# High and low value parts side by side in one stationary operand of the first attention

## The edit

The high and low values of a head now lie side by side in one stationary operand, 32 columns of its 128 (16 high, 16 low). Each head then has four value products instead of six; the product of low values and low probabilities is now among them. Heads form three groups of four, each in a bank of its own, so the row sums, the finish and the projection come three times, on 128 partitions; the projection weight is loaded with each row twice, by 12 transfers, which adds the two halves. Values are copied in six pieces per engine instead of four, the zeroed value buffer is half as large, and the zeroing of `xparts` moves behind the layer norm. The queries added at the end are the split ones, which already lie in the 32-row layout. Finish and projection of the groups have new places in the order. Score products stay as they were.

```diff
-VCOLS = 2 * TT * HEADS0 * 128
-ZERO_EARLY = 4096
-N_ZERO = ZERO_EARLY // 1024 + (VCOLS - ZERO_EARLY) // 256
+N_ZERO = TT * HEADS0 * 128 // 1024
+QUADS = HEADS0 // 4
...
-        pT0 = parts[:, 2 * VP:2 * VP + 4 * TT * TOK].rearrange("p (a b t n) -> p a b t n", a=2, b=2, t=TT)
+        pT0 = parts[:, VP:VP + 4 * TT * TOK].rearrange("p (a b t n) -> p a b t n", a=2, b=2, t=TT)
...
-        def values_of(part, jt, h):
-            at = part * VP + (jt * HEADS0 + h) * 128
+        def values_of(jt, h):
+            at = (jt * HEADS0 + h) * 128
...
-        def value_columns(part, jt, g):
-            at = part * VP + (jt * HEADS0 + g * G0) * 128
-            return parts[:, at:at + GH[g] * (128 + HD0)].rearrange("p (h x) -> p h x", x=128 + HD0)[:, :, 0:HD0]
+        def value_columns(part, jt, t):
+            at = (jt * HEADS0 + 4 * t) * 128 + HD0 * part
+            return parts[:, at:at + 4 * (128 + 2 * HD0)].rearrange("p (h x) -> p h x", x=128 + 2 * HD0)[:, :, 0:HD0]
...
-        oT0, oT1 = late[:, 0:TOK], late[0:64, TOK:2 * TOK]
+        oT = [late[:, 0:TOK], late[:, TOK:2 * TOK], ubuf[:, TOK:2 * TOK]]
...
-        rrow = [late[:, 3 * TOK:4 * TOK], ubuf[0:64, 0:TOK]]
+        rrow = [late[:, 3 * TOK:4 * TOK], ubuf[:, 0:TOK], late[:, 3 * TOK:4 * TOK]]
...
-        SCORE_BANK, PT_BANK, O0_BANK, ROW_BANK = [3, 4, 5], [6, 7], [1, 0], 5
+        SCORE_BANK, PT_BANK, O0_BANK, ROW_BANK = [3, 4, 5], [6, 7], [1, 5, 0], [2, 2, 4]
...
-            sp.dma_start(wp[:, :, :], wp_d).then_inc(ld["wp"], 16)
+            for t in range(QUADS):
+                for r in range(4):
+                    at = (HD0 * (4 * (t % 2) + r) * 2 + t // 2) * CH
+                    twice = bass.AP(wp_d.tensor, at, [[0, 2], [2 * CH, HD0], [1, CH]])
+                    sp.dma_start(wp[32 * r:32 * (r + 1), t, :], twice).then_inc(ld["wp"], 16)
...
-            zero_values(0, ZERO_EARLY, 1024)
+            zero_values(0, VP, 1024)
...
-            zero_values(ZERO_EARLY, 2 * VP, 256)
...
-            pool.wait_ge(S["score_done"], HEADS0)
-            pool.memset(xparts[:, :].bitcast(fp32), 0.0).then_inc(S["v1p_zeroed"], 1)
-
...
+            pool.memset(xparts[:, :].bitcast(fp32), 0.0).then_inc(S["v1p_zeroed"], 1)
...
-                    for g in range(2):
-                        src = bank[V_BANK][:, jt * CH + 128 * g:jt * CH + 128 * g + GH[g] * HD0].rearrange("p (h d) -> p h d", d=HD0)
-                        act.activation(value_columns(0, jt, g), src, ACT.Copy).then_inc(S["vhi_done"], 1)
+                    for t in range(QUADS):
+                        src = bank[V_BANK][:, jt * CH + 4 * HD0 * t:jt * CH + 4 * HD0 * (t + 1)].rearrange("p (h d) -> p h d", d=HD0)
+                        act.activation(value_columns(0, jt, t), src, ACT.Copy).then_inc(S["vhi_done"], 1)
...
-            def sum_rows(g):
-                n = GH[g] * HD0
-                act.wait_ge(S["rrow_ps"], g + 1)
-                act.activation(rrow[g][0:n, :], bank[ROW_BANK][0:n, g * TOK:(g + 1) * TOK], ACT.Copy).then_inc(S["rrow_done"], 1)
+            def sum_rows(t):
+                act.wait_ge(S["rrow_ps"], t + 1)
+                if t == 2:
+                    act.wait_ge(S["on_done"], 1)
+                act.activation(rrow[t][:, :], bank[ROW_BANK[t]][:, 0:TOK], ACT.Copy).then_inc(S["rrow_done"], 1)
...
+                if h in (7, 11):
+                    sum_rows((h - 7) // 4)
...
-                if h == G0 + 2:
-                    sum_rows(0)
...
-            sum_rows(1)
+            sum_rows(2)
...
-            def reciprocal_sums(g):
-                dve.wait_ge(S["p_done"], TT * (G0, HEADS0)[g])
-                heads = slice(G0 * g, G0 * g + GH[g])
+            def reciprocal_sums(t):
+                dve.wait_ge(S["p_done"], TT * 4 * (t + 1))
+                heads = slice(4 * t, 4 * (t + 1))
...
-                dve.wait_ge(S["rrec_done"], g + 1)
-                if g == 1:
-                    dve.wait_ge(S["rrow_ps"], 1)
-                dve.tensor_copy(rrep[:, :, 0:GH[g] * HD0].rearrange("p t (h d) -> p t h d", d=HD0),
-                                rrec0[:, :, heads].unsqueeze(3).broadcast_to([128, TT, GH[g], HD0])).then_inc(S["rrep_done"], 1)
-
-            def finish_heads(g):
-                n = GH[g] * HD0
-                dve.wait_ge(S["o_done"], (G0, HEADS0)[g])
-                dve.wait_ge(S["rrow_done"], g + 1)
-                dve.tensor_tensor((oT0, oT1)[g][:, :], bank[O0_BANK[g]][0:n, 0:TOK], rrow[g][0:n, :], ALU.mult).then_inc(S["on_done"], 1)
-                dve.wait_ge(S["on_done"], g + 1)
-                dve.tensor_tensor((oT0, oT1)[g][:, :], (oT0, oT1)[g][:, :], (q0, q1v1)[g][0:n, :], ALU.add).then_inc(S["oT_done"], 1)
+                dve.wait_ge(S["rrec_done"], t + 1)
+                if t:
+                    dve.wait_ge(S["rrow_ps"], t)
+                dve.tensor_copy(rrep[:, :, :].rearrange("p t (h d) -> p t h d", d=2 * HD0),
+                                rrec0[:, :, heads].unsqueeze(3).broadcast_to([128, TT, 4, 2 * HD0])).then_inc(S["rrep_done"], 1)
+
+            def finish_heads(t):
+                dve.wait_ge(S["o_done"], 4 * (t + 1))
+                dve.wait_ge(S["rrow_done"], t + 1)
+                dve.tensor_tensor(oT[t], bank[O0_BANK[t]][:, 0:TOK], rrow[t], ALU.mult).then_inc(S["on_done"], 1)
+                dve.wait_ge(S["on_done"], t + 1)
+                dve.tensor_tensor(oT[t], oT[t], qparts[t].bitcast(fp32), ALU.add).then_inc(S["oT_done"], 1)
...
-                if h == HEADS0 - 1:
+                if h == 8:
                     finish_heads(0)
...
-                if h == G0:
-                    reciprocal_sums(0)
-            reciprocal_sums(1)
+                if h in (5, 9):
+                    reciprocal_sums((h - 5) // 4)
+            reciprocal_sums(2)
+            finish_heads(1)
             low_transposed0(HEADS0 - 1)
-            finish_heads(1)
+            finish_heads(2)
...
-                    pe.wait_ge(S["vlo_done"], 2 * TT)
-                g, hh = divmod(h, G0)
-                terms = [(jt, p, v) for p, v in ((0, 0), (0, 1), (1, 0)) for jt in range(TT)]
-                for n, (jt, p, v) in enumerate(terms):
-                    if n == 2 * TT:
+                    pe.wait_ge(S["vlo_done"], QUADS * TT)
+                if h == 4:
+                    pe.wait_ge(S["nrm_done"], 5)
+                t, r = divmod(h, 4)
+                for p in range(2):
+                    if p:
...
-                    last = mm(bank[O0_BANK[g]][:, 0:TOK], values_of(v, jt, h), pT0[:, h % 2, p, jt, :],
-                              start=(hh == 0 and n == 0), stop=(hh == GH[g] - 1 and n == len(terms) - 1))
+                    for jt in range(TT):
+                        last = mm(bank[O0_BANK[t]][:, 0:TOK], values_of(jt, h), pT0[:, h % 2, p, jt, :],
+                                  start=(r == p == jt == 0), stop=(r == 3 and p == jt == 1))
...
-            def sum_rows(g):
-                pe.wait_ge(S["rrep_done"], g + 1)
-                if g == 0:
-                    pe.wait_ge(S["nrm_done"], 5)
-                n = GH[g] * HD0
-                for it in range(TT):
-                    last = tr(bank[ROW_BANK][0:n, g * TOK + it * 128:g * TOK + (it + 1) * 128], rrep[:, it, 0:n], ident)
+            def sum_rows(t):
+                pe.wait_ge(S["rrep_done"], t + 1)
+                if t == 1:
+                    pe.wait_ge(S["rrow_done"], 1)
+                for it in range(TT):
+                    last = tr(bank[ROW_BANK[t]][:, it * 128:(it + 1) * 128], rrep[:, it, :], ident)
...
-                pe.wait_ge(ld["wp"], 16)
+                pe.wait_ge(ld["wp"], 16 * 4 * QUADS)
...
-                    last = mm(bank[PROJ_BANK[it]][:, 0:CH], (oT0, oT1)[g][:, it * 128:(it + 1) * 128], wp[0:GH[g] * HD0, g, :], start=(g == 0), stop=(g == 1))
-                    if g == 1:
+                    last = mm(bank[PROJ_BANK[it]][:, 0:CH], oT[g][:, it * 128:(it + 1) * 128], wp[:, g, :], start=(g == 0), stop=(g == 2))
+                    if g == 2:
...
-                if h == G0 + 1:
-                    sum_rows(0)
+                if h in (6, 10):
+                    sum_rows((h - 6) // 4)
...
             values0(HEADS0 - 2)
-            sum_rows(1)
+            project_out(0)
+            sum_rows(2)
             values0(HEADS0 - 1)
-            project_out(0)
             project_out(1)
+            project_out(2)
```

More of the change, by code:

```diff
@@ L78, in build @@
         relx = [sb("relx0", 128, 2, (2 * IMG - 1) * G0), sb("relx1", 64, 2, (2 * IMG - 1) * (HEADS0 - G0))]
-        wp = sb("wp", 128, 2, CH)
+        wp = sb("wp", 128, QUADS, CH)
         w1cat = sb("w1cat", KC, NK, 2 * HEADS1 * DK + HEADS1 * DV)
@@ L359, in _ @@
                                    ALU.mult, ALU.mult).then_inc(S["wpos_built"], 1)
-            pool.wait_ge(S["v1p_zeroed"], 1)
             def zero_low(e):
@@ L760, in low_values @@
             def low_values():
-                dve.wait_ge(S["vhi_done"], 2 * TT)
```

(7 more changed lines are left out.)

## The computation

```python
attn = jnp.einsum('bqc,bkc->bqk', qf * scale, kf)
...
attn = attn.reshape(B * nh, H, W, H, W) + rel_h[:, :, :, :, None] + rel_w[:, :, :, None, :]
attn = jax.nn.softmax(attn.reshape(B * nh, H * W, H * W), axis=-1)
o = attn @ vf
o = o.reshape(B, nh, H, W, hd).transpose(0, 2, 3, 1, 4).reshape(B, H, W, nh * hd)
...
return o @ w_proj.T + b_proj
```

## Where the time went without the edit

| what | us |
|---|---|
| median of three runs | 166.88 (166.81 to 166.97) |
| the profiled execution: its own time | 166.89 |
| the profiled execution: span in the trace | 165.1 |
| busy: PE (TensorE) / DVE (VectorE) | 156.5 / 115.1 |
| busy: ACT (ScalarE) / POOL (GpSimd) | 92.3 / 103.2 |
| value products L1110: 72 | 11.9 busy, mean 300 ns |
| bias additions L346: 24 | 18.7 busy, mean 804 ns |
| exponentials L493: 24 | 12.0 busy, mean 501 ns |
| row-sum copy on ScalarE L505, first of two | 0.365 |
| zeroing of `xparts` L350 | 1.384 |

### Its profile

The page is one execution under the profiler, slowest core; times in us unless marked ns, Lnnn a source line. Parts: engine busy times, 40 slices in busy tenths (PEclk is TensorE's granted clock), DMA queues, the critical chain, the costliest instruction groups (busy, mean ns, idle before and its releaser), DMA issues.

```text
span 165.1 us, 2968 instructions
## 1 busy us (share of the span) xinstructions
PE 156.5 (95%) x1006; PEld 135.8 (82%) x1006; DVE 115.1 (70%) x285; ACT 92.3 (56%) x216; POOL 103.2 (63%) x169
## 2 busy tenths in 40 slices
PE   7679999999999998899999999999999999999992
PEld 5368476568788887787998897999999999999992
DVE  0537989958876786696577725569988688686842
ACT  3121626579677878492798844285766666654200
POOL 8599921668647596999456396018996779390000
PEclk9999999999999999999999999999999999999999
DMA  5980032104980000050400000018567655400001
GB/s 163 275 266 0 0 123 64 37 7 122 313 364 7 0 0 0 5 193 0 143 4 2 2 0 0 4 16 320 191 181 256 237 155 186 142 0 2 4 0 48
DMA packets 6479, 15.81 MB, mean 96 GB/s; under 512 B 1785, under 2 KB 3777, under 8 KB 6465
## 3 DMA queue, kind: packets, MB, share of 16 engines
q1 hardware_dynamic: 6176, 15.18, 28.4%
q10 hardware_dynamic: 288, 0.45, 0.9%
HBM read 14.62 MB, written 0.96 MB: 94 GB/s over the span
## 4 chain that ended last, share of the span: by engine, by line
PE 83%; DVE 5%; DMA 4%; ACT 2%; POOL 2%; issue 1%; ACTq 0%; POOLq 0%
PE bank L1328 18%; PE bank L1348 11%; PE bank L1110 6%; PE bank L1349 5%; PE bank L1022 5%; PE bank L990 5%; PE bank L1217 4%; DMA cols<-in_cols 4%; PE bank L1098 3%; PE bank L1083 3%; PE bank L1224 2%; PE bank L1250 2%; PE bank L1186 2%; POOL tapw L314 2%; PE bank L1084 2%; PE bank L1257 2%
## 5 line engine op out<-in xcount | busy, mean ns | idle before, releaser
L370 POOL TENSOR_TENSOR wsplit<-wraw,wsplit 128x256 fp32r<-128x256 f32 (+2 forms) x58 | 46.6, 835 | 19.8 <-ACT wsplit L441 18.3
L1328 PE MATMUL bank<-xparts,wsplit 128*128 128x256 f32 x192 | 29.4, 283 | 0.1
L1348 PE MATMUL bank<-wsplit,parts 128*128 128x384 f32 x96 | 28.0, 360 | 0.0
L346 POOL TENSOR_TENSOR attn<-relt 128x256 f32<-128x256 f32 x24 | 18.7, 804 | 14.6 <-DVE nmax L755 8.3
L441 ACT ACTIVATE wsplit<-wraw 128x1536 fp32r<-128x1536 f32 (+1 forms) x16 | 21.2, 1328 | 9.9 <-PE bank L1349 7.3
L1328 PEld LDWEIGHTS bank<-xparts,wsplit 128*128 128x128 f32 x192 | 26.1, 189 | 0.3 <-issue 0.2
L1349 PE MATMUL bank<-wsplit,parts 128*128 128x192 f32 x96 | 24.0, 250 | 0.0
L616 ACT ACTIVATE parts<-bank 128x512 fp32r<-128x512 f32 x24 | 14.3, 598 | 11.3 <-PE bank L1328 11.3
L961 DVE SCALAR_TENSOR_TENSOR x<-bank,tokw,x 128x192 f32<-128x192 f32 x30 | 12.5, 417 | 8.7 <-PE bank L1349 8.2
L909 DVE SCALAR_TENSOR_TENSOR parts<-bank,parts 128x512 fp32r<-128x512 f32 x24 | 15.6, 681 | 3.9 <-ACT parts L616 3.8
L1349 PEld LDWEIGHTS bank<-wsplit,parts 128*128 128x128 f32 x96 | 18.3, 191 | 0.0
(11 more groups left out here) (196 smaller groups left out, 326.6 us busy)
## 6 DMA issues: line engine op xcount, KB each, us to landing
wraw<-in_wexp SPq DMA_DIRECT2D x8, 768.0 KB, 4.8
wraw<-in_wexp SPq DMA_DIRECT2D x8, 576.0 KB, 3.9
cst<-in_cst SPq DMA_DIRECT2D x1, 544.0 KB, 7.6
rel_products<-ubuf SPq DMA_DIRECT2D x2, 248.0 KB, 2.0
wqkv<-in_wqkv SPq DMA_DIRECT2D x1, 432.0 KB, 6.0
cst<-in_cst ACTq DMA_DIRECT2D x1, 376.5 KB, 4.6
w1cat<-in_w1cat SPq DMA_DIRECT2D x1, 336.0 KB, 7.0
wout<-in_wout SPq DMA_DIRECT2D x1, 288.0 KB, 2.9
```

Of the source, the lines that this page charges most:

```text
L346: pool.tensor_tensor(bias0[:, h % 2, it, :].rearrange("p (a b) -> p a b", a=IMG), rh, rw, ALU.add).then_inc(S["bias_done"], 1)
L370: pool.tensor_tensor(w[:, 1, c:d], wraw[0:p, e % 2, c:d], w[:, 0, c:d].bitcast(fp32), ALU.subtract).then_inc(S[done], 1)
L1328: last = mm(halves(UP_BANK[u % 4], TOK)[:, i, :], wt, x[:, :], start=(n == 0), stop=(n == len(terms) - 1))
L1348: mm(y, h_hi[:, e % 2, hh, t], w[:, :, c], start=(hh == 0), stop=False)
```

## Timing with the edit

New time over old: 1.0365, so slower.

The changed kernel takes 172.98 us (median of four, 171.97 to 174.01) where the kernel before took 166.88 us beside it (median of three, 166.81 to 166.97): ratio 1.0365, 95% interval 1.0273 to 1.0458. A fourth execution of the kernel before took 184.84 us in a slower state of the chip, and executions in that state are left out of every time in this document. The forecast was 166.2 us. The profiled execution took 172.28 us, span 170.3 us, 5.2 us more than before.

The account below looks back on a forecast made before the run. TensorE was taken to set the head loop's pace. From 166.88 us, -1.8 for the loop, +0.1 for value copies and +1.1 for the tail gave -0.6, about 166.2 us, range 165.1 to 167.1 us.

Parts of the forecast that it names:

- The step that failed: GpSimd's 1.38 us zeroing ahead of the first weight split: most delay called absorbed between 74.09 and 75.87 us, no term.
- the sum: The forecast's total for the whole kernel: -1.8 + 0.1 + 1.1 = -0.6 us, from 166.88 to about 166.2 us.
- The head loop: First attention, TensorE setting the pace: two of six value products fewer, some 0.23 us per head, eight times, 1.8 us gained.
- 1.7 us net: Head loop up to the last head's scores: the 1.8 us gain less 0.1 us charged for value copies.
- the estimate of 0.3 us: Early in the head loop: more, smaller value copies cost ScalarE and VectorE some 0.3 us each.
- The 0.1 us charged for them: Early in the head loop: the value copies' charge in the total, kept small because TensorE runs warm-up products there.
- The tail: Last head through projection: second group's multiply and addition before VectorE's low part, row-sum copy on ScalarE, +1.1 us.
- The rival: Head loop held at about 1.95 us by ScalarE's and VectorE's order: 0.4 us gained, 167.7 us; chance of slower 0.16.

## Looking back

### Why the prediction was wrong

The forecast was 166.2 us, -0.6 us; the kernel takes 172.98 us, 3.65% more than before.

**The main cause is the moved zeroing, by way of VectorE.** The change moved the 1.38 us zeroing of `xparts` on GpSimd behind the layer norm, and with it the two short waits for ScalarE (0.24 and 0.16 us) vanished from GpSimd's stream. VectorE makes two of the four low parts ("corrections") of the positional features. Its correction reads two operands from SBUF, as GpSimd's instructions do; it was kept waiting by the gapless stream and took 4.95 us instead of 1.34 us. TensorE, which needs it, stood 3.56 us instead of 0.24 us. With the zeroing put back ahead the changed kernel took 167.48 us against 166.57 us of the kernel before; with the zeroing alone moved, the kernel before took 172.38 and 173.94 us. With one of the two operands read from PSUM (and the diagonal mask left out of that low part) the correction took 0.69 us on the average, beside the same GpSimd stream. That the vanished waits are what shuts VectorE out fits all the traces (with half of the zeroing moved they were gone as well, and the kernel took 172.14 us against 166.28 us), but no run put a wait back by itself.

**The step that failed** was the one that gave the moved zeroing no term in the sum. It compared the end of GpSimd's second correction (74.09 us) with the start of the first product that reads one (75.87 us) and took most of the delay as absorbed in between. For GpSimd's own corrections that was true; they ended at 74.29 us. But the product waits for four corrections, and two are VectorE's. The delay's price was read from the slack of the instructions that move, not from what their stream holds up on another engine: +3.32 us of waiting, and the low clock behind it.

**The low clock was not in the sum either.** After TensorE had been idle for 3.56 us its granted clock was 0.52 on the average over the next 5.54 us (0.50 from 78.52 to 83.50 us, 0.68 from there to 84.06 us); the same 16 products had taken 3.07 us at 1.00. That is +2.47 us on top of the wait's +3.32 us. With a wait of 1.09 us, when GpSimd waited for its own result ahead of each weight piece, the clock stayed at 1.00.

**The head loop: right in its mechanism, smaller in its gain.** Two products fewer per head were to shorten a head from 2.00 to about 1.78 us; it measured 1.78 us. Up to the last head's scores that was to give 1.7 us net; it gave 1.26 us (24.64 to 23.38 us from the first scores). The first group's multiply and addition came into VectorE's order in the middle of the loop, which the sum had not charged: the addition took 0.76 us beside GpSimd's bias additions where 0.42 us is its time alone, and that head took 2.43 us. More, smaller copies of the values cost the two engines 0.13 us each, less than the estimate of 0.3 us: six of ScalarE's took 0.81 us where four had taken 0.68 us, six of VectorE's 0.87 us where four had taken 0.74 us. The 0.1 us charged for them did not show: from the first head's scores to the third head's both kernels took 4.52 us.

**The tail: right in its mechanism, too small in size.** From the last head's scores to the end of the projection it was priced at +1.1 us and measured +1.57 us (7.17 to 8.74 us). The second group's finish does stand ahead of the last low part, which began behind it at 59.56 us. Unpriced was the copy that repeats the last reciprocals: 0.90 us beside a GpSimd zeroing of 0.74 us, where it took 0.31 us for the group before. Together, the first attention is 0.31 us slower, not 0.6 us faster, so even without the moved zeroing the forecast of faster would have missed.

**The rival** named for a slower outcome, 167.7 us, had ScalarE's and VectorE's order hold every head at 1.95 us. Heads without other work in them ran at 1.78 us, so it did not occur as named; VectorE's order did hold one head, the one of 2.43 us.

On VectorE and GpSimd the traces show that the correction took 4.95 us with two SBUF inputs and 0.69 us with one, beside the same stream. The wait was longer than one instruction of GpSimd's: in the changed kernel VectorE was passed over at five ends of GpSimd's instructions (73.0 to 76.3 us), which last 0.74 to 1.28 us each. Only the last piece, at 76.95 us, was slow beside it: 0.92 us, where it took 0.45 us in the kernel before.

### What to carry to other kernels

Before moving work on GpSimd, list VectorE's instructions that read two SBUF operands beside its stream, and price the move by what they hold up, not by the slack of the moved work. A gapless run of GpSimd instructions held such a VectorE instruction for 4.64 to 5.34 us here. Three remedies worked: one operand read from PSUM (0.69 us per correction), GpSimd waiting for its own result at a boundary (2.21 us for the first correction), and a semaphore that keeps GpSimd's next pieces back until VectorE is through (2.81 us for both corrections). A long wait of TensorE has to be priced with the low clock behind it: behind waits of 3.00, 3.56 and 3.70 us the granted clock was 0.73, 0.52 and 0.52 over the next 4.51, 5.54 and 5.62 us, and behind one of 1.09 us it stayed at 1.00.

### What the runs showed of the hardware that was not expected

Who got in went with GpSimd's short waits. VectorE's first correction lasted 1.34 us in the kernel before, where GpSimd's running correction had itself come out of a wait of 0.16 us for ScalarE, although the boundary behind it had no gap. It lasted 4.64 us with half of the zeroing moved, where that correction followed its predecessor without a wait, although VectorE asked just as early in it (0.31 us after its start, against 0.47 us in the kernel before). With GpSimd made to wait for its own result behind its two corrections, VectorE got in at that boundary. Why a wait ahead of the running instruction opens a later, gapless boundary was not tried and stays open.

Once VectorE was in, both engines were slower: in the kernel before, GpSimd's first two weight pieces took 1.17 us each beside VectorE's corrections of 1.34 and 1.21 us, where such a piece took 0.74 us while VectorE was held out, and such a correction 0.68 us with GpSimd idle.
